# Six uneven parts instead of four even ones, sums for pairs of blocks, and a written-out tail

### What does this kernel compute?

```python
def gnn(x, edge_attr, W1, b1, W2, b2, coef, src, dst):
    h = tanh(edge_attr @ W1 + b1) @ W2 + b2          # 200000 x 64
    msg = x[dst] * h                                 # gather by dst (sorted)
    attn = exp(msg @ coef)                           # 200000 x 1
    num = segment_sum(msg * attn, src, 12500)        # src is in random order
    den = segment_sum(broadcast(attn), src, 12500)
    return where(den > 0, num / den, num)
out = layernorm(x + gnn(...))                        # over the 64 numbers of a node
```

### Which lines change?

The four parts become six, of 80, 104, 80, 56, 36 and 35 steps, with buckets of 4, 5, 4, 3, 2 and 2 chunks. The reading back and summing of the first five parts is now done for two blocks at a time (a unit): one load, one `picks`, products into two halves of one bank, one addition. Which step takes how many units stands in two tables, UNITS (written-out stretches of eight steps) and LOOPS (loops of such stretches, with the units of each). The first unit of a part now comes in the fourth step after the part's end, where it came in the twelfth. In the tail the one-hot matrix is the stationary side, so that sums come out node-major in one of four banks; the copy by ScalarE and the turning back are gone; loads and picks are for 4 and 3 blocks at a time, nodes are finished 14 blocks at a time (at the end 7, 4 and 3), and the last scaling moves from ScalarE to VectorE. The tail's loops are written out. The diff is cut: most removed lines are those of the listing above.

```diff
-BODIES = (0, 13, 26, 39)
-PARTS = len(BODIES)
-CAP = (5, 5, 5, 4)
-FULL = (448, 448, 448, 320)
+STARTS = (0, 80, 184, 264, 320, 356)
+PARTS = len(STARTS)
+CAP = (4, 5, 4, 3, 2, 2)
+FULL = (304, 432, 304, 208, 112, 112)
+RINGS = (4, 6, 8, 8, 12)
+PICKS = (4, 3, 4, 5, 8)
+UNITS = {10: ((0, 4, 6, 16),), 22: ((0, 1, 0, 16),), 23: ((1, 3, 6, 16),), 24: ((1, 3, 0, 16),), 32: ((1, 1, 0, 16),),
+         33: ((2, 5, 6, 16),), 34: ((2, 4, 0, 16),),
+         40: ((3, 9, 6, 16),), 41: ((3, 12, 0, 16),), 42: ((3, 12, 0, 16),), 43: ((3, 12, 0, 16),),
+         44: ((3, 4, 0, 8), (4, 1, 14, 16)), 45: ((4, 12, 0, 16),), 46: ((4, 12, 0, 16),), 47: ((4, 12, 0, 16),), 48: ((4, 12, 0, 14),)}
+LOOPS = {2: (8, None, 0, ((1, 12),)), 11: (11, 0, 4, ((2, 8),)), 25: (7, 1, 6, ((3, 12),)), 35: (5, 2, 8, ((4, 16), (5, 16)))}
+LOOP_AT = (4, 6, 9, 0, 0)
...
-    TAIL = (PARTS - 1) * NB
-    PLANS = (((0, 10), 8, 11, ()), ((0, 10), 8, 11, ()), ((0, 6), 12, 7, (8,)))
-    CLEARS = (6, BODIES[1] - 2) + tuple(p[2] for p in PLANS[:PARTS - 2])
+    NU = NB // 2
+    TAIL = (PARTS - 1) * NU
+    CLEARS = (7,) + tuple(next(n for n, _, _, cl in LOOPS.values() if c in dict(cl)) + 1 for c in range(1, PARTS))
+    SUBS = [(7 * g + a, n) for g in range(NF) for a, n in ((0, 4), (4, 3))]
+    GROUPS = [(7 * g, 7, 2 * g, 2 * g + 1) for g in range(NF - 1)] + [(7 * (NF - 1), 4, 2 * NF - 2, 2 * NF - 2),
+                                                                     (7 * NF - 3, 3, 2 * NF - 1, 2 * NF - 1)]
+    FINISH = [(14 * f, 14, 2 * f + 1) for f in range(6)] + [(84, 7, 12), (91, 4, 13), (95, 3, 14)]
+    SHARED = 7
...
-    LAG = 2
+    LAG = 1
...
-        psTail = [[bank[0], bank[1]], [bank[2], bank[4]]]
+        psTail = [bank[0], bank[1], bank[2], bank[4]]
...
-            def block(g, b, u, use, prev, c):
-                if isinstance(b, int) and b == 0:
+            def put(un):
+                if un.first:
                     for v in range(UNROLL):
-                        sp.wait_ge(scattered[v], 16 * J * BODIES[c + 1])
-                if prev is not None:
-                    sp.wait_ge(sum_made, prev + 1)
-                sp.dma_start(back0[:, u, :, :], rows_dram[bass.ds(b * (CAP[c] * P) + PART[c], CAP[c] * P), :].rearrange("(p k) f -> p k f", k=CAP[c])).then_inc(back0_in[u], 16)
+                        sp.wait_ge(scattered[v], 16 * J * len(range(v, STARTS[un.c + 1], UNROLL)))
+                if not isinstance(un.free, int) or un.free > 0:
+                    sp.wait_ge(sum_made, un.free)
+                C = CAP[un.c] * P
+                sp.dma_start(back0[un.c][:, un.v, :, :, :],
+                             rows_dram[bass.ds(un.b * C + PART[un.c], 2 * C), :].rearrange("(b p k) f -> p b k f", b=2, k=CAP[un.c])).then_inc(back0_in[un.v], 16)
...
                 sp.wait_ge(scattered[u], 16 * J * len(range(u, NG, UNROLL)))
             C = CAP[-1] * P
-            for k in range(FB):
-                sp.dma_start(back1[:, k, :, :], rows_dram[PART[-1] + k * C:PART[-1] + (k + 1) * C, :].rearrange("(p k) f -> p k f", p=P)).then_inc(back1_in[k], 16)
-            with sp.Fori(1, NF) as i:
-                for k in range(FB):
-                    sp.wait_ge(sum_made, i * FB + (TAIL + k + 1 - FB))
-                    sp.dma_start(back1[:, k, :, :],
-                                 rows_dram[bass.ds(i * (FB * C) + (PART[-1] + k * C), C), :].rearrange("(p k) f -> p k f", p=P)).then_inc(back1_in[k], 16)
+            for k, (b, n) in enumerate(SUBS):
+                if k >= TR:
+                    sp.wait_ge(sum_made, TAIL + k - TR + 1)
+                sp.dma_start(back1[:, k % TR, 0:n, :, :],
+                             rows_dram[PART[-1] + b * C:PART[-1] + (b + n) * C, :].rearrange("(b p k) f -> p b k f", b=n, k=CAP[-1])).then_inc(back1_in[k % TR], 16)
...
+            waiting = []
+            def sums(un):
+                pe.wait_ge(pick_ready, un.g + 1)
+                late(pe, sum_kept, un.g - 1)
+                for b in range(2):
+                    for k in range(CAP[un.c]):
+                        m = pe.matmul(psSums[un.half][:, b * ACC:(b + 1) * ACC], pick0[un.c][:, un.pick, b * CAP[un.c] + k, :],
+                                      back0[un.c][:, un.v, b, k, 0:ACC], start=(k == 0), stop=(k == CAP[un.c] - 1))
                 m.then_inc(sum_made, 1)
...
+            def put(un):
+                waiting.append(un)
+                if len(waiting) > LAG:
+                    sums(waiting.pop(0))
+            def flush():
+                sums(waiting.pop(0))
+            def tail():
+                for a, (b, n, k0, k1) in enumerate(GROUPS):
+                    late(pe, sums_ready, a - len(psTail) + 1)
+                    for k in range(k0, k1 + 1):
+                        bk, nk = SUBS[k]
+                        pe.wait_ge(pick_ready, TAIL + k + 1)
+                        for j in range(nk):
+                            o = psTail[a % len(psTail)][:, (bk - b + j) * ACC:(bk - b + j + 1) * ACC]
+                            for h in range(CAP[-1]):
+                                m = pe.matmul(o, pick1[:, k % TP, j * CAP[-1] + h, :], back1[:, k % TR, j, h, 0:ACC], start=(h == 0), stop=(h == CAP[-1] - 1))
+                        m.then_inc(sum_made, 1)
...
+            def finish(f, again=0):
+                b, n, _ = FINISH[f]
+                q = place(f)
+                turn = f + len(FINISH) * again + 1
+                if f < SHARED:
+                    act.wait_ge(y_centred, f + SHARED * again + 1)
+                    for k in range(n):
+                        m = nc.scalar.activation(sq[:, k, :], y[q][:, k, :], ACT.Square, accum_out=var[:, q, k, :])
+                else:
+                    act.wait_ge(mean_ready, turn)
+                    for k in range(n):
+                        m = nc.scalar.activation(sq[:, k, :], y[q][:, k, :], ACT.Square, bias=mean[:, q, k, :], accum_out=var[:, q, k, :])
                 m.then_inc(y_squared, 1)
                 act.wait_ge(y_squared, turn)
...
+                nc.scalar.activation(var[:, q, 0:n, :], var[:, q, 0:n, :], ACT.Sqrt, scale=1.0 / D, bias=eps[:, 0:1]).then_inc(std_ready, 1)
+            def send(f, again=0):
+                b, n, _ = FINISH[f]
+                q = place(f)
+                act.wait_ge(y_ready, f + len(FINISH) * again + 1)
+                if b + n < NB:
+                    act.dma_start(out[b * P:(b + n) * P, :].rearrange("(b p) f -> p b f", p=P), y[q][:, 0:n, :]).then_inc(out_done[q], 16)
                 else:
...
+                    act.dma_start(out[b * P:(b + n - 1) * P, :].rearrange("(b p) f -> p b f", p=P), y[q][:, 0:n - 1, :]).then_inc(out_done[q], 16)
+                    act.dma_start(out[(NB - 1) * P:N, :], y[q][0:NL, n - 1, :]).then_inc(out_done[q], 16)
...
+            def keep(un):
+                if isinstance(un.g, int) and un.g == 0:
                     dve.wait_ge(acc_cleared, 1)
...
+                dve.wait_ge(sum_made, un.g + 1)
+                nc.vector.tensor_tensor(acc[:, bass.ds(un.b, 2), :], acc[:, bass.ds(un.b, 2), :],
+                                        psSums[un.half][:, 0:2 * ACC].rearrange("p (b f) -> p b f", b=2), ALU.add).then_inc(sum_kept, 1)
+            def put(un):
+                if len(waiting) > LAG:
+                    keep(waiting.pop(0))
+                waiting.append(un)
+                dve.wait_ge(back0_in[un.v], un.use * 16 + 16)
+                if isinstance(un.g, int) and un.g == 0:
                     dve.wait_ge(windows_checked, 1)
...
+                if not isinstance(un.unpicked, int) or un.unpicked > 0:
+                    dve.wait_ge(sum_made, un.unpicked)
+                picks(pick0[un.c][:, un.pick, :, :],
+                      back0[un.c][:, un.v, :, :, LOW:LOW + 1].rearrange("p b k f -> p (b k) f")).then_inc(pick_ready, 1)
+            def tail():
+                events = {}
+                for a, (b, n, k0, k1) in enumerate(GROUPS):
+                    events.setdefault(k1 + 2, []).append((add_sums, a))
+                for f, (b, n, a) in enumerate(FINISH):
+                    k = GROUPS[a][3] + 2
+                    events.setdefault(k, []).append((finish_first, f))
+                    events.setdefault(min(k + 3, 30), []).append((finish_second, f))
+                    events.setdefault(min(k + 7, 31), []).append((finish_third, f))
+                for k in range(max(events) + 1):
+                    if k < len(SUBS):
+                        b, n = SUBS[k]
+                        dve.wait_ge(back1_in[k % TR], (k // TR + 1) * 16)
+                        if k >= TP:
+                            dve.wait_ge(sum_made, TAIL + k - TP + 1)
+                        picks(pick1[:, k % TP, 0:2 * n, :],
+                              back1[:, k % TR, 0:n, :, LOW:LOW + 1].rearrange("p b k f -> p (b k) f")).then_inc(pick_ready, 1)
+                    for do, f in events.get(k, ()):
+                        do(f)
+            def add_sums(a):
```

(182 more changed lines are left out.)

213 lines of the change are left out of this document (53 added, 160 removed).

### What did one profiled run look like?

How to read it: one execution, slowest core, us unless ns; L and a number is a source line. 1 busy time by engine, 2 the same in 40 slices (tenths; PEclk the granted TensorE clock), 3 DMA queues, 4 the chain that set the end, 5 groups by cost and what they waited for, 6 DMA issues and landing times.

```text
span 2152.6 us, 55305 instructions
## 1 busy us (share of the span) xinstructions
PE 1799.2 (84%) x15578; PEld 1407.4 (65%) x15578; DVE 1392.6 (65%) x3611; ACT 983.6 (46%) x3873; POOL 1560.1 (72%) x1617
## 2 busy tenths in 40 slices
PE   5878777676798899989879889988987999999395
PEld 3555555454577777777757767777765778777395
DVE  5755545545576766766667667766765777777285
ACT  3654444444444444444444444444444444444066
POOL 3777777777777777777777777777777777777543
PEclk9998889989899989988999999998998999999698
DMA  5543333334544444544444444444444555453264
GB/s 159 139 115 89 91 102 92 95 98 119 151 128 131 126 128 123 134 129 120 120 123 125 131 128 127 126 131 123 126 112 113 140 133 134 134 138 99 63 161 101
DMA packets 288693, 261.31 MB, mean 121 GB/s; under 512 B 124363, under 2 KB 237726, under 8 KB 288618
## 3 DMA queue, kind: packets, MB, share of 16 engines
q1 hardware_dynamic: 221954, 199.20, 35.7%
q0 software_dynamic: 50048, 52.95, 7.6%
q10 hardware_dynamic: 16616, 8.27, 1.6%
HBM read 183.35 MB, written 76.88 MB: 121 GB/s over the span
## 4 chain that ended last, share of the span: by engine, by line
POOL 55%; issue 21%; PE 13%; DMA 5%; ACT 2%; DVE 2%; SPq 1%; POOLq 1%; DVEq 0%; ACTq 0%
POOL scattered_rows L548 55%; PE bank L734 4%; DMA scattered_rows<-rows,slot 4%; PE bank L710 2%; PE bank L649 2%; ACT rows L815 1%; PE bank L659 1%; PE bank L666 1%; PE bank L632 1%; PE bank L640 1%; PE bank L630 1%; PE bank L647 1%; PE bank L616 1%; DMA win<-in_x 0%; PE bank L613 0%
## 5 line engine op out<-in xcount | busy, mean ns | idle before, releaser
L548 POOL DMA_INDIRECT scattered_rows<-rows,slot x1564 | 1516.0, 969 | 508.5 <-issue 461.7
L1072 DVE TENSOR_REDUCE slot<-bank 128x4 uint32<-128x396 f32 x391 | 221.6, 567 | 523.4 <-DMA scattered_rows<-rows,slot 508.0
L832 ACT COPY edT<-bank 128x256 f32<-128x256 f32 x391 | 145.4, 372 | 615.5 <-PE bank L640 614.1
L710 PEld LDWEIGHTS bank<-back_all,index_f 128*128 128x128 f32 x2940 | 382.1, 198 | 48.2 <-issue 34.7
L815 ACT ACTIVATE rows<-rows 128x64 f32<-128x64 f32 x1564 | 411.7, 337 | 0.1
L710 PE MATMUL bank<-back_all,index_f 128*128 128x65 f32 x2940 | 374.1, 276 | 23.0 <-DVE acc L1122 23.0
L824 ACT COPY xg<-bank 128x256 f32<-128x256 f32 x391 | 145.5, 372 | 436.5 <-PE bank L659 425.8
L649 PE MATMUL bank<-W2d,h 128*128 128x128 f32 x1564 | 306.4, 323 | 0.0
L666 PE MATMUL bank<-edT,W1d 128*128 128x256 f32 x782 | 287.1, 451 | 4.3 <-ACT edT L832 4.3
L613 PE MATMUL bank<-hot,drop_own 128*128 128x396 bf16 x391 | 138.4, 354 | 162.3 <-DVE slot L1072 159.5
L649 PEld LDWEIGHTS bank<-W2d,h 128*128 128x128 f32 x1564 | 226.4, 209 | 52.6 <-issue 12.2
(11 more groups left out here) (119 smaller groups left out, 2761.4 us busy)
## 6 DMA issues: line engine op xcount, KB each, us to landing
ed<-in_edge_attr SPq DMA_DIRECT2D x390, 128.0 KB
rel_all<-relative_dst SPq DMA_DIRECT2D x194, 256.0 KB
back_all<-scattered_rows SPq DMA_DIRECT2D x294, 165.0 KB, 3.2
scattered_rows<-rows,slot POOLq DMA_INDIRECT x1564
scattered_rows<-zero SPq DMA_DIRECT2D x33, 396.0 KB, 4.6
index_i<-scattered_rows SPq DMA_DIRECT2D x98, 132.0 KB, 2.2
win<-in_x SPq DMA_DIRECT2D x391, 32.0 KB
scattered_rows<-zero ACTq DMA_DIRECT2D x7, 693.0 KB
```

The costliest lines, as they stand in the source:

```text
L548: nc.gpsimd.indirect_dma_start(out=rows_dram[:, :], out_offset=bass.IndirectOffsetOnAxis(ap=slot[:, v, j:j + 1], axis=0), in_=rows[:, v, j ...
L710: m = pe.matmul(psSums[u % 2][:, 0:ACC], pick0[:, u % PR, k, :], back0[:, u, k, 0:ACC], start=(k == 0), stop=(k == CAP[c] - 1))
L1072: nc.vector.tensor_reduce(slot[:, u, :], psRank[:, 0:J * NBK].rearrange("p (j b) -> p j b", j=J), AX.X, ALU.max).then_inc(slot_ready, 1)
```

### What were the times without the change?

| what | us |
|---|---|
| median of 3 runs | 2156.61 (2156.12 to 2156.98) |
| profiled execution, its own time | 2154.7 |
| its span | 2152.6 |
| end of GpSimd's last indirect DMA | 2027.2 |
| busy in the span: PE / DVE / ACT / POOL | 1799.2 / 1392.6 / 983.6 / 1560.1 |
| busy from 2060 to 2152: PE / DVE / ACT / POOL | 70.8 / 65.7 / 59.7 / 36.1 |

### What did the forecast say?

GpSimd's scatters were taken to bound the kernel until the tail. There 98.7 + 22 - 65 - 12 gave 44 us gained, against 7 us lost ahead: 2156.6 - 44 + 7 = 2120 us, between 2107 and 2139 us.

### What happened to the run time?

New time over old: 1.0224, so slower.

The changed kernel takes 2203.72 us (median of 4 runs, 2202.13 to 2209.85) against 2156.80 us before: a ratio of 1.0224, 95% interval 1.0211 to 1.0236. It is slower, where it had been forecast clearly faster. The profiled execution took 2202.36 us, its span is 2200.5 us.

A forecast was written before the change was run, and what follows sets the result against it.

The forecast's parts named there:

- GpSimd's scatters bound the kernel until the tail: Ahead of the tail: 1564 indirect DMAs at 1.27 us each set the pace until 2027.2 us, unchanged by the change.
- the load queue's wait and fuller steps together cost 7 us: Ahead of the tail: first units waiting for scatters three steps old, plus TensorE's filled stretches, lose 7 us together.
- the strongest way to a slower kernel: At all five part ends: the load queue's wait starves TensorE, 10 us each, 50 us, giving 2163 us; slower had chance 0.04.
- 72 chunks in eight steps just fill TensorE: Three stretches ahead of the tail: twelve more chunks add 3.0 us to TensorE's 37.8 of 40.7 us and fill it.
- a chunk costs TensorE at most 2 x 127 ns in the tail, and VectorE sets the pace there: In the tail: 196 chunks take TensorE 50 us, so VectorE, estimated at 65 us, should set the pace.
- VectorE needs 65 us for the tail's sums and 12 us come after: In the tail: picks 30 us, adding, reducing and scaling 30 us, gaps 5 us; then 12 us for the end pieces.
- The sum: Whole kernel: 2156.6 us less 44 us gained in the tail plus 7 us lost ahead of it gives 2120 us.

### Why was the prediction wrong?

**The main cause.** The change is slower because it moves the first read-back of each part from eleven steps after the part's end to three. The queue that issues it is also the one that loads the edges and windows of the coming steps, and it stops at the wait for the part's last scatters. TensorE and VectorE starve for up to 28 us, and GpSimd, whose scatters are the bottleneck, goes dry by 6 to 15 us at each of the five part ends. With the parts ended four steps earlier, and everything else as in the change, the kernel took 2160.5 us in place of 2203.7 us: 43 us, nearly the whole of the 47 us by which the change is slower. Two smaller causes, fuller steps (15 us) and a half clock in the tail (26 us), took what the new tail would have won otherwise, 40 us (125.4 us less 85.0 us).

**That GpSimd's scatters bound the kernel until the tail**, at 1.27 us each: right. All that was lost ahead of the tail is seen as gaps between scatters, and with the causes taken away the pace is 1.27 us again.

**That the load queue's wait and fuller steps together cost 7 us**: the step that failed, by 55 us; the last scatter ended 62 us later. The wait accounts for 42 us of them, the fuller steps for 15 us, and 5 us are left, 2.8 us of them ahead of step 8. The 7 us were taken without a row behind them. Both mechanisms were named, and the first even as the strongest way to a slower kernel (10 us at each end, 50 us in all; 38.8 us were measured as gaps, and 42 us with what follows them), but slower was given a chance of 0.04 only. What was missed is a comparison that the code allowed. The slot of step s waits for the scatters of step s-8, so the other engines are up to eight steps ahead of GpSimd, and the load queue is three steps ahead of those. A wait for scatters only three steps old then holds the queue until the engines' lead is used up. With a distance of seven steps the gaps were gone, and the kernel before had eleven.

**That 72 chunks in eight steps just fill TensorE** (37.8 + 3.0 = 40.8 us of 40.7): TensorE's work was nearly well sized, 41.5 us measured, for twelve more chunks added 3.9 us and not 3.0; the conclusion was not. A stretch that is just filled leaves nothing for waits, and these were put at nothing: TensorE waited 4.0 us for the one-hot matrices that VectorE makes, so that the eight steps took 45.5 us. With 64 chunks in eight steps it was busy for all of 40.7 us and nothing was lost. With two thirds of the fourth part's products left out, the four eights from step 320 took 163.7 us in place of 179.0 us: 15 us.

**That a chunk costs TensorE at most 2 x 127 ns in the tail, and VectorE sets the pace there**: wrong by the clock. In the tail a record took 214 ns, 428 ns a chunk, because the granted clock stayed at 0.50 for 84 us in which TensorE was never idle. The 127 ns came from a stretch where the same products stand among others at a clock near 1.00; that the clock depends on what runs in the tail was not considered. The Trainium skill, "TensorE: Matmul & The Clock Gate", section "What's actually happening", puts it so: "the default state is throttled, and activity releases the throttle". The trace agrees as to the idle stretch ahead of the tail (0.50) and to the tail of before (0.83, then 1.00); it differs if being busy is taken for activity, for here TensorE was busy 8.00 of 8.00 us at 0.50. With the operands changed over, so that 128 columns move, the tail took 85.0 us in place of 111.3 us.

**That VectorE needs 65 us for the tail's sums and 12 us come after, 81 us with the first load**: right in the main, once the clock is up. With the operands changed over VectorE took 64.8 us from its first pick to its last addition (2088.80 to 2153.58 us), and 15.5 us and not 12 came after, 85.0 us in all. The 64.8 us hold some luck: in the middle 14 blocks took 8.37 us where the estimate had 9.3 us, and the start and the last blocks made up for it.

**The sum.** 2120 us had been forecast. What was lost ahead of the tail is worth 55 us (62 in place of 7) and what the tail did not win 30 us (14 in place of 44; 26 us by the clock and 4 us by the end, which was taken too short), together 85 us, against 83.7 us between forecast and result. The kernel with all three causes taken away together (part ends earlier, the products left out, operands changed over) took 2121.0 us. It does not compute the right sums and is no better version; what a change that keeps the sums right would reach was not tried.

### What carries over to other kernels?

A wait put into a queue also holds back everything that this queue issues afterwards. Before a dependent load is moved forward, count in steps how old its condition is at that point, against how far the queue and its consumers run ahead of the bottleneck. Here seven steps cost nothing, and three cost 43 us.

Do not fill an engine's stretch to the last microsecond. TensorE took 64 chunks in eight steps without a loss, busy 40.7 of 40.7 us; with 72 its work was 0.8 us too long, and 4.0 us of waits for VectorE came on top each time. And a duration of a product may be carried from one stretch to another only together with the clock that its stretch had.

### What did the runs show of the hardware that was not expected?

- TensorE can be busy without a gap for 84 us and keep the half clock: 392 fp32 records that move 65 columns for each load of a 128 x 128 stationary side took 214 ns each at a granted clock of 0.50.
- It did not hold a full clock either: entered at 1.00, after 18 us of other products (128 moving columns each), the same tail fell to 0.50 some 18 us later.
- Moving more can be faster: 128 columns for each load, with the same stationary side, ran at 1.00 with 117 ns a record, and the part behind the last scatter took 85.3 us in place of 111.3 us. With the 65 columns made the stationary side it was 113 ns and 85.0 us. The first ran once; the second also stood in the kernel with all three edits, where that part took 85.9 us.
- In the steps ahead of the tail, where 65-column products of the same kind stand among others of 64 to 396 columns, the clock was 1.00 (72 chunks in eight steps). How many of one kind are borne was not tried.
